# A layer norm's statistics and root taken for two token tiles and then for the third, with a scaling moved behind the norm

### What is the reference?

```python
h = concat(x[:, 0:369], x[:, 3:372], x[:, 6:375]) @ tok_W.T + tok_b   # 369 x 256
z = layernorm(h)                                                      # first norm
gate, u = split(z @ Wi.T)                                             # 384 each
u = causal_conv4(u)
forget, inp = split(u @ Wg.T + bg)
alpha = exp(-8 * softplus(forget_base) * sigmoid(forget))
xt = sqrt(1 - alpha**2 + 1e-6) * sigmoid(inp) * u
s = scan(s * alpha + xt)                                              # along time
h = h + (gelu(gate) * s) @ Wo.T
h = h + gelu(layernorm(h) @ bw1.T + b1) @ bw2.T + b2                  # bw = alpha * sign(w)
```

### What does the change do?

The first norm of sequence i+1 in steps 1 to 14 is taken in two pieces. `moments` runs on tiles 0 and 1 as soon as they have statistics, ahead of the bias addition of tile 2, and then on tile 2 (in step 1 both stand behind tile 2's addition); GpSimd's power is issued once for two tiles and once for one. The normalisations of two tiles and of one follow each other directly, and the scaling of the recurrence's input term, first two chunks, moves from ahead of the normalisation to behind it, next to that of the third chunk. `norm_step` gives the semaphore counts. The second norm is as before.

```diff
@@ -228,6 +228,12 @@
                 return ps[0:TT, BANK_FFN_LAST[n - NSEQ][t], 0:DIM]
             return ps[0:TT, BANK_FFN:BANK_FFN + 2].rearrange("p b n -> p (b n)")[:, t * DIM:(t + 1) * DIM]
 
+        def norm_step(n, which, tiles):
+
+            if which == 1:
+                return n + 1
+            return n + 1 if n < 2 else 2 * n - 1 + (tiles.stop == NT)
+
         def exists(i):
 
             return not isinstance(i, int) or 0 <= i < NSEQ
@@ -301,10 +307,10 @@
                 hi, lo = (x1_h, x1_l) if at(n, 1) else (x_h[:, :, :], x_l[:, :, :])
                 pool.tensor_tensor(lo, x_raw[:, p], raw(hi), ALU.subtract).then_inc(x_split, 1)
 
-            def rsqrt(n, which):
-
-                pool.wait_ge(veps_ready[which], n + 1)
-                pool.tensor_tensor(rstd[which][0:TT, :], var_eps[which][0:TT, :], mhalf[0:TT, :],
+            def rsqrt(n, which, tiles=slice(0, NT)):
+
+                pool.wait_ge(veps_ready[which], norm_step(n, which, tiles))
+                pool.tensor_tensor(rstd[which][0:TT, tiles], var_eps[which][0:TT, tiles], mhalf[0:TT, tiles],
                                    ALU.pow).then_inc(rstd_ready[which], 1)
 
             def residual(n, p):
@@ -326,7 +332,8 @@
                 if at(i, 1):
                     residual(0, 0)
                 if exists(i + 1) and not at(i, 0):
-                    rsqrt(i + 1, 0)
+                    rsqrt(i + 1, 0, slice(0, 2))
+                    rsqrt(i + 1, 0, slice(2, NT))
                 if exists(i + 2):
                     split_x(i + 2, p)
                 if not at(i, 0):
@@ -655,29 +662,30 @@
                     dve.wait_ge(h_ready, 3 * n + t + 1)
                     dve.bn_stats(stats[0][0:TT, t], h[0:TT, p, t]).then_inc(bn_ready[0], 1)
 
-            def moments(n, which):
-
-
-                st, mo = stats[which][0:TT], moment[which]
-                dve.wait_ge(bn_ready[which], 3 * n + 3)
-                dve.tensor_tensor(mo[0:TT, :, 0:2], st[:, :, 1:3], st[:, :, 4:6], ALU.add).then_inc(sums_ready[which], 1)
-                dve.tensor_tensor(mo[0:TT, :, 2], st[:, :, 1], st[:, :, 4], ALU.subtract).then_inc(sums_ready[which], 1)
-                dve.wait_ge(sums_ready[which], 2 * n + 2)
-                dve.tensor_scalar(mo[0:TT, :, 3], mo[0:TT, :, 1], 1.0 / DIM, LN_EPS, ALU.mult,
+            def moments(n, which, tiles=slice(0, NT)):
+
+
+                st, mo = stats[which][0:TT, tiles], moment[which][0:TT, tiles]
+                k = norm_step(n, which, tiles)
+                dve.wait_ge(bn_ready[which], 3 * n + tiles.stop)
+                dve.tensor_tensor(mo[:, :, 0:2], st[:, :, 1:3], st[:, :, 4:6], ALU.add).then_inc(sums_ready[which], 1)
+                dve.tensor_tensor(mo[:, :, 2], st[:, :, 1], st[:, :, 4], ALU.subtract).then_inc(sums_ready[which], 1)
+                dve.wait_ge(sums_ready[which], 2 * k)
+                dve.tensor_scalar(mo[:, :, 3], mo[:, :, 1], 1.0 / DIM, LN_EPS, ALU.mult,
                                   ALU.add).then_inc(terms_ready[which], 1)
-                dve.scalar_tensor_tensor(out=mo[0:TT, :, 4], in0=mo[0:TT, :, 2], scalar=0.25, in1=mo[0:TT, :, 2],
+                dve.scalar_tensor_tensor(out=mo[:, :, 4], in0=mo[:, :, 2], scalar=0.25, in1=mo[:, :, 2],
                                          op0=ALU.mult, op1=ALU.mult).then_inc(terms_ready[which], 1)
-                dve.tensor_scalar(mean[which][0:TT, :], mo[0:TT, :, 0], 0.5, None, ALU.mult).then_inc(
+                dve.tensor_scalar(mean[which][0:TT, tiles], mo[:, :, 0], 0.5, None, ALU.mult).then_inc(
                     terms_ready[which], 1)
-                dve.wait_ge(terms_ready[which], 3 * n + 3)
-                dve.tensor_tensor(var_eps[which][0:TT, :], mo[0:TT, :, 3], mo[0:TT, :, 4], ALU.add).then_inc(
+                dve.wait_ge(terms_ready[which], 3 * k)
+                dve.tensor_tensor(var_eps[which][0:TT, tiles], mo[:, :, 3], mo[:, :, 4], ALU.add).then_inc(
                     veps_ready[which], 1)
 
-            def norm(n, p, which, xn, ready, transposed):
-
-                dve.wait_ge(rstd_ready[which], n + 1)
+            def norm(n, p, which, xn, ready, transposed, tiles=slice(0, NT)):
+
+                dve.wait_ge(rstd_ready[which], norm_step(n, which, tiles))
                 need(dve, transposed, 2 * n)
-                for t in range(NT):
+                for t in range(NT)[tiles]:
                     dve.tensor_scalar(xn[0:TT, t], h[0:TT, p, t], mean[which][0:TT, t:t + 1],
                                       rstd[which][0:TT, t:t + 1], ALU.subtract, ALU.mult).then_inc(ready, 1)
 
@@ -896,10 +904,15 @@
                     add_tok(2, 0, (2,))
                 else:
                     xb_low(i - 1)
-                    add_tok(i + 1, 1 - p)
-                moments(i + 1, 0)
+                    add_tok(i + 1, 1 - p, (0, 1))
+                    moments(i + 1, 0, slice(0, 2))
+                    add_tok(i + 1, 1 - p, (2,))
+                if at(i, 1):
+                    moments(2, 0, slice(0, 2))
+                moments(i + 1, 0, slice(2, NT))
+                norm(i + 1, 1 - p, 0, xn1, xn1_ready, t1_done, slice(0, 2))
+                norm(i + 1, 1 - p, 0, xn1, xn1_ready, t1_done, slice(2, NT))
                 scale_input(i, 0, 2)
-                norm(i + 1, 1 - p, 0, xn1, xn1_ready, t1_done)
                 scale_input(i, 2, 3)
                 recur(i, range(0, 1))
                 xa_low(i + 1, BANK_T1)
```

### What does the profiler show before the change?

How to read it: one execution, slowest core, us unless ns; L and a number is a source line. 1 busy time by engine, 2 the same in 40 slices (tenths; PEclk the granted TensorE clock), 3 DMA queues, 4 the chain that set the end, 5 groups by cost and what they waited for, 6 DMA issues and landing times.

```text
span 643.9 us, 10847 instructions
## 1 busy us (share of the span) xinstructions
PE 623.8 (97%) x4288; PEld 611.7 (95%) x4288; DVE 468.9 (73%) x990; ACT 433.8 (67%) x639; POOL 146.0 (23%) x131
## 2 busy tenths in 40 slices
PE   9799999999999999999999999999999999999885
PEld 8798999999999999999999999999999999999785
DVE  6947686786858768685877858587785858778774
ACT  5587775848577584866848586684858758485843
POOL 5330312031131302212130221204013120400230
PEclk9989899999999999999999999999999999999989
DMA  8300001001010000101000010100101010000001
GB/s 302 138 1 2 1 0 32 18 1 49 1 49 1 28 21 2 49 1 47 3 20 30 1 48 1 43 7 5 45 2 47 2 39 11 2 24 1 24 1 48
DMA packets 9609, 18.41 MB, mean 29 GB/s; under 512 B 582, under 2 KB 6486, under 8 KB 9174
## 3 DMA queue, kind: packets, MB, share of 16 engines
q1 hardware_dynamic: 9270, 17.43, 8.0%
q10 hardware_dynamic: 288, 0.28, 0.3%
HBM read 11.67 MB, written 6.05 MB: 28 GB/s over the span
## 4 chain that ended last, share of the span: by engine, by line
PE 78%; DVE 9%; issue 7%; POOL 3%; ACT 1%; DMA 1%; POOLq 0%; DVEq 0%; ACTq 0%
PE ps L947 76%; PE ps L1005 3%; POOL rstd L307 2%; DVE xn L681 2%; DVE uc L702 1%; DVE state L747 1%; DVE state L740 1%; DVE stats L656 1%; DVE h L653 1%; DMA par<-params 1%; DVE xa_l L687 0%; DVE sp L613 0%; POOL outb L341 0%; DVE wg_l L791 0%; POOL outb L320 0%
## 5 line engine op out<-in xcount | busy, mean ns | idle before, releaser
L947 PE MATMUL ps<-u_h,wg_h 128*128 128x370 f32 x288 | 97.1, 337 | 5.8 <-DVE u_l L722 5.8
L947 PE MATMUL ps<-u_h,wg_l 128*128 128x370 f32 x288 | 97.2, 338 | 0.0
L947 PE MATMUL ps<-u_l,wg_h 128*128 128x370 f32 x288 | 96.0, 333 | 0.0
L307 POOL TENSOR_TENSOR rstd<-var_eps,mhalf 123x3 f32<-123x3 f32 x32 | 38.1, 1190 | 239.5 <-DVE var_eps L673 239.5
L947 PE MATMUL ps<-w_sign,g_h 128*123 128x256 f32 x384 | 89.7, 282 | 0.0
L947 PE MATMUL ps<-w_sign,g_l 128*123 128x256 f32 x384 | 89.5, 282 | 0.0
L947 PE MATMUL ps<-xb_h,w_sign 128*128 128x370 f32 x256 | 86.7, 339 | 2.0 <-DVE xb_l L733 1.9
L947 PE MATMUL ps<-xb_l,w_sign 128*128 128x370 f32 x256 | 85.0, 332 | 0.0
L702 DVE SCALAR_TENSOR_TENSOR uc<-ps,par,uc 128x368 f32<-128x368 f32 (+2 forms) x144 | 77.0, 593 | 1.2 <-ACT uc L428 0.8
L302 POOL TENSOR_TENSOR x_l<-x_raw,x_h 128x750 fp32r<-128x750 f32 x15 | 31.1, 2072 | 201.4 <-ACT x_h L402 201.4
L496 ACT ACTIVATE g<-ps,par,alpha 128x369 f32<-128x369 f32 x128 | 74.3, 668 | 2.4 <-PE ps L947 2.2
(11 more groups left out here) (127 smaller groups left out, 1559.9 us busy)
## 6 DMA issues: line engine op xcount, KB each, us to landing
x_raw<-xT SPq DMA_DIRECT2D x16, 375.0 KB, 9.2
out<-outb SPq DMA_DIRECT2D x15, 369.0 KB
g<-wgT SPq DMA_DIRECT2D x1, 1152.0 KB, 10.6
stage_a<-w1T SPq DMA_DIRECT2D x1, 1024.0 KB, 5.7
stage_b<-w2T SPq DMA_DIRECT2D x1, 1024.0 KB, 4.9
stage_a<-wtokT SPq DMA_DIRECT2D x2, 384.0 KB, 6.1
stage_b<-wiT SPq DMA_DIRECT2D x1, 768.0 KB, 8.3
g<-woT SPq DMA_DIRECT2D x1, 384.0 KB, 2.9
```

The lines of the kernel that those rows point to most:

```text
L307: pool.tensor_tensor(rstd[which][0:TT, :], var_eps[which][0:TT, :], mhalf[0:TT, :], ALU.pow).then_inc(rstd_ready[which], 1)
L947: ins = pe.matmul(acc, a, b, start=(first and k == 0), stop=(last and k == len(pairs) - 1))
```

### How long did it take before?

| | before |
|---|---|
| measured, median of 3 | 646.39 us |
| profiled execution | 645.7 us, span 643.9 us |
| PE busy | 623.8 us (97%) |
| DVE busy | 468.9 us (73%), 990 instructions |
| ACT busy | 433.8 us (67%) |
| POOL busy | 146.0 us (23%), 131 instructions |
| chain that ended last | PE 78%, DVE 9%, issue 7%, POOL 3% |
| granted TensorE clock, mean | 0.99 of full speed |

### What was predicted before the run?

TensorE, busy 97% of the span, was taken to bound the kernel. The wait's 0.36 us and some 0.1 us at the transposes, 0.45 us times 14, gave 6.3 us and 640.1 us; expected 641.0 us, range 639.0 to 647.5 us.

### Did it help?

Run time went down by 1.3%.

The changed kernel took 638.56 us (median of 6 runs, 635.55 to 641.16) against 646.52 us (median of 6 runs, 644.22 to 649.89) of the kernel before: the ratio is 0.9874, with a 95% interval from 0.9836 to 0.9913. That is 8 us less, and just under the low end of the range, 639.0 us.

The account below looks back on a forecast made before the run.

Parts of the forecast that it names:

- the wait: TensorE at the input projection's start, for VectorE's low part: 0.36 us in each of 14 steps, to be gained nearly whole.
- The root's time: GpSimd's root in the first norm: 1.49 us beside VectorE's scaling; the second root was to take 0.85 us after the change.
- the transposes' term: First norm's transposes on TensorE, 0.81 us against the second norm's 0.63 us: some 0.1 us a step to be gained.
- a root held up by the normalisations: GpSimd's root beside VectorE's normalisations: held up as by the scaling, by 0.2 to 0.3 us, shrinking the gain.
- a new wait on the convolution's low parts: Ahead of the gate matmuls: these low parts come only just in time and might become TensorE's new wait; no size given.
- The other side: Second root still 1.49 us, scaling unhidden, low part 0.25 us later in 14 steps: 650 us; slower by over 1%, chance 0.05.

### Why was the prediction nearly right, and its range was not?

**What bounds the kernel: right.** The forecast said that TensorE bounds the kernel and waits only for the low part of the transposed first norm, plus a little at the transposes. After the change the wait is gone (5.0 us in 14 waits before, 0.3 us in one wait after), the transposes take 0.63 us where they took 0.81 us, and a step takes 37.33 us in place of 37.85 us. The measured time fell from 646.52 to 638.56 us, ratio 0.9874 (0.9836 to 0.9913).

**The main cause, shown.** It is the split: statistics and root of two tiles are ready before the third tile's are, so that VectorE norms two tiles while GpSimd takes the third tile's root. Its wait of 0.76 us for the root is gone, and though it now has the scaling to do behind the normalisations, it comes to the low part 0.55 us sooner in a steady step. With the split alone, the scaling left in its old place ahead of the normalisations, steps took the same 37.33 us, and the times agreed when both were timed side by side (639.63 and 639.76 us against 647.55 us of the kernel before). Moments, root and normalisation were split together in every such run; which of them could have stayed whole was not tried. With the move alone a step grew to 38.05 us and the kernel took 648.39 us against 646.18 us.

**The root's time: right mechanism, a size too large.** The forecast took it that the scaling held GpSimd's root up, from 1.49 us beside it and 0.85 us without. That is confirmed: in the kernel before with the scaling alone moved behind the normalisation the root of three tiles took 0.87 us, and with the scaling in its old place but cut into two instructions it took 1.10 us, ending 0.7 us behind the first of them just as it had ended 0.7 us behind the undivided one. The Trainium skill says, in SBUF — State Buffer, section "Who interferes with whom", that a VectorE instruction with two SBUF inputs contends with a GpSimd instruction that reads SBUF. This trace agrees with that: 1.49 us beside such an instruction, 0.87 us without. The same section of the Trainium skill lets a VectorE instruction with at most one SBUF input, outside its two-port modes, run without contention. The trace fits that: the root of one tile beside the normalisations took 0.67 us, less than the 0.71 us of the root of two tiles ahead of it. Which mode the normalisations ran in no row shows. By the forecast this root was to take 0.85 us, as one of three elements; with one element it took 0.67 us, and the low part came 0.55 us sooner in place of 0.4 us.

**The sum: the transposes' term too small, and one step too many.** The forecast added 0.36 us for the wait, "nearly whole", and "some 0.1 us at the transposes", 0.45 us a step and 6.3 us in 14 steps, for 640.1 us. A steady step gained 0.52 us. The transposes' term was mis-sized: they gave 0.18 us (0.81 us before, 0.63 us after), the whole difference that the forecast itself had named between the two groups. On the other hand only 13 steps gained so much. Step 1, where both pieces' moments come behind the third tile's bias addition, gained 0.1 us, and its wait of 0.3 us stayed; with the scaling left in its old place it gained 0.35 us. 13 times 0.52 us and 0.1 us are 6.9 us. Runs of equal mean granted clock come close to that, 6.5 to 6.8 us in the medians.

**The likeliest time and the range: the step that failed.** The forecast set its likeliest time, 641.0 us, above its own sum, for a root held up by the normalisations and for a new wait on the convolution's low parts; neither came. It put the low end of the range at 639.0 us with nothing for the spread of the measurement. Even both gaps closed whole in 14 steps, 14 times 0.54 us or 7.6 us, lead to 638.8 us, just beyond that end. The 6.9 us that the steps gained lead from 646.39 us to 639.5 us, inside the range. The median of 638.56 us lies 0.4 us below it, because the medians differ by 8.0 us, 1.1 us more than the steps gained. That excess fits the clock that TensorE is granted in the first 80 and last 50 us. The six runs of the changed kernel went from 635.55 us (mean clock 0.995) over 639.88 us (0.987) to 641.16 us (0.990). At a mean clock of 0.987 or 0.988 the kernel before took 646.44 us in the median and the changed one 639.55 to 640.10 us, 6.3 to 6.9 us less. So what the forecast put at nothing, this spread, was worth 1.1 us, and which way it fell was luck. That the spread is all of the 1.1 us is inferred: of the kernel before, the first comparison recorded the clock of one run only. The forecast gave a chance of 0.33 to faster by over 1%; the ratio says 1.3%, the steps alone 1.1%.

**The other side.** It was to be a second root that still took 1.49 us and a scaling no longer hidden, for 650 us. The kernel with the move alone shows the second half of it: 0.20 us a step longer. With the split the first half is harmless. Even with a root of 1.18 us, as with the scaling left in place, VectorE has two tiles to norm meanwhile.

### What carries over to other kernels?

In a step that one engine fills, list every stretch in which it goes slower than its twin elsewhere in the step, not only the waits that the profile names: 0.18 of the 0.54 us stood in no list of waits of a steady step, only in the difference of two groups of six transposes. The small cross-engine step at the end of a reduction (here a power of three numbers on GpSimd) is best hidden by giving it the parts that are ready; work put beside it to fill the wait should not be a VectorE instruction with two SBUF inputs, or should be cut so that GpSimd gets in early. And when the best case is closing gaps that rows give exactly, the range's end has to lie beyond their full sum, by as much as medians of one kernel differ. Count the steps that gain, too: the first one here, built differently, gained 0.1 us in place of 0.52 us.

### What did the runs show that was not expected?

Cutting one VectorE scaling of 0.93 us into two, with no other edit, shortened the step by 0.39 us of the 0.52 us that the whole change brings. By the steps that is 5.5 us; the medians, 638.71 us against 646.18 us, differ by 7.5 us, with more of its runs at the higher mean clocks. The two halves took 0.99 us together, so the cut cost 0.06 us and let the root end 0.39 us sooner; the second half was not held up in turn, although the root was at work beside it.

The one-element root beside the scaling took 1.18 us, from 301.75 to 302.93, and ended 0.41 us behind the scaling, where a three-element root ended 0.72 us behind it. A root of one, two and three elements took 0.67, 0.71 and 0.86 us where no two-input scaling ran beside it, so most of its time is not per element.

Runs of one kernel spread by 7 to 9 us side by side (642.37 to 651.07 us for the kernel before) with a mean granted clock of 0.985 to 0.995. In the profiles at hand the clock is 1.00 all the way from 80 to 590 us, so the difference in clock arises in the first 80 and the last 50 us. With 4 runs each, two kernels of equal steps looked 3.3 us apart (640.79 us and 637.50 us), with intervals that did not overlap, and timed again they were equal; the length of a step from the trace told them equal at once.
